# Conditional feed-forward with low-rank experts: first up-projection contracted by halves, its loads reshaped, three matmul groups reordered

## The edit

Up 0 runs the first contraction half of seven tiles in seven PSUM banks, then the second half of the tiles in turn, with `low_in` after the fourth; the eighth tile, whose bank `low_in` uses, comes whole. wi is held by contraction halves and comes in three pieces (128 KB, 384 KB, 512 KB), each an array of its own in memory; a half of x is one unbroken array too. The splits on ScalarE and VectorE follow that order, and both expert `bi` splits go ahead of the low-rank input's. In up 1, the rank matmuls of tiles 0 and 1 go ahead of main tile 5, and hidden tiles 0 and 1 ahead of the last wo split. In up 2 and up 3, main tile 1 and the rank matmuls of tile 0 go ahead of the last `fin` of the down stage.

```diff
--- before.py
+++ after.py
-    PIECES = [(0, 1), (1, 2), (2, 4), (4, 8)]
-
-    SPLITS = [(0, 1), (1, 2), (2, 4), (4, 6), (6, 8)]
-    PIECE_FOR, SPLIT_OF = [0, 1, 2, 3, 3], [0, 1, 2, 2, 3, 3, 4, 4]
+    PIECES = [(wi_a, 0, 0, 2), (wi_b, 0, 2, MF), (wi_c, 1, 0, MF)]
+
+    SPLITS = [(0, 0, 0, 2), (1, 0, 2, 5), (1, 0, 5, MF), (2, 1, 0, 4), (2, 1, 4, MF)]
+    SPLIT_OF = [[0, 0, 1, 1, 1, 2, 2, 2], [3, 3, 3, 3, 4, 4, 4, 4]]
...
-        wi_raw = sb("wi_raw", [P, MF, KD, P])
+        wi_raw = sb("wi_raw", [P, KD, MF, P])
...
-                    sp.dma_start(x_raw[:, k, :], xt[step, :, k, :]).then_inc(x_in[k], 16)
+                    sp.dma_start(x_raw[:, k, :], xt[step, k, :, :]).then_inc(x_in[k], 16)
...
-                a, z = PIECES[i]
-                sp.dma_start(wi_raw[:, a:z, :, :], wit[:, a:z, :, :]).then_inc(wi_in[i], 16)
+                piece, k, a, z = PIECES[i]
+                sp.dma_start(wi_raw[:, k, a:z, :], piece).then_inc(wi_in[i], 16)
...
-            sp.dma_start(x_raw[:, 0, :], xt[0, :, 0, :]).then_inc(x_in[0], 16)
-            load_wi(0)
-            sp.dma_start(x_raw[:, 1, :], xt[0, :, 1, :]).then_inc(x_in[1], 16)
-            load_wi(3)
+            sp.dma_start(x_raw[:, 0, :], xt[0, 0, :, :]).then_inc(x_in[0], 16)
+            load_wi(1)
+            sp.dma_start(x_raw[:, 1, :], xt[0, 1, :, :]).then_inc(x_in[1], 16)
+            load_wi(2)
             sp.wait_ge(ids_in, 16)
...
-            for i in (1, 2):
-                a, z = PIECES[i]
-                act.dma_start(wi_raw[:, a:z, :, :], wit[:, a:z, :, :]).then_inc(wi_in[i], 16)
+            piece, k, a, z = PIECES[0]
+            act.dma_start(wi_raw[:, k, a:z, :], piece).then_inc(wi_in[0], 16)
...
-            split_x(0)
-            for i in range(1, len(SPLITS)):
-                split_wi(i)
-            split_bi(0, 0)
+            split_x(0, 0)
+            split_wi(1)
+            split_wi(2)
+            split_x(0, 1)
+            split_wi(3)
+            split_wi(4)
+            for b in range(PAIR):
+                split_bi(0, b)
             low_part(0)
-            split_bi(0, 1)
-            split_x(1)
+            for k in range(KD):
+                split_x(1, k)
...
             split_wo(0)
             low_part(1)
-            for i in range(1, NG):
-                split_wo(i)
-            for m in range(MF):
+            split_wo(1)
+            split_wo(2)
+            hidden(1, 0)
+            hidden(1, 1)
+            split_wo(3)
+            for m in range(2, MF):
...
             rest_wi(0)
             rest_x(0, 0)
+            rest_wi(1)
+            rest_wi(2)
             rest_x(0, 1)
-            for i in range(1, len(SPLITS)):
-                rest_wi(i)
-            rest_bi(0)
+            rest_wi(3)
+            rest_wi(4)
+            for b in range(PAIR):
+                rest_bi(b)
             rest_low(0)
-            rest_bi(1)
-            rest_x(1, 0)
-            rest_x(1, 1)
+            for k in range(KD):
+                rest_x(1, k)
...
             wo_add(2)
+            hidden_rest(1, 0)
+            hidden_rest(1, 1)
             wo_add(3)
-            for m in range(MF):
+            for m in range(2, MF):
...
+            def up_half(step, m, k):
+                bank = up_bank(step, m)
+                if k == 0:
+                    if step == 0:
+                        if m == MF - 1:
+                            pe.wait_ge(low_lo, 1)
+                    elif step == 1:
+                        if m == 0:
+                            pe.wait_ge(x_lo, 2 * KD)
+                        pe.wait_ge(hid_lo, (1, 2, 3, 4, 5, 6, MF + 1, MF + 2)[m])
+                    else:
+                        if m in (2, 3):
+                            pe.wait_ge(added, (step - 2) * TT + m + 1)
+                        if m >= 4:
+                            pe.wait_ge(hid_lo, step * MF + m - 3)
+                for sw, sx in ((HI, HI), (LO, HI), (HI, LO)):
+                    if step == 0:
+                        split = SPLIT_OF[k][m]
+                        if sw == HI and m == 0:
+                            pe.wait_ge(x_hi if sx == HI else x_lo, k + 1)
+                        if sw == LO:
+                            pe.wait_ge(wi_lo, split + 1)
+                        elif sx == HI and split == 0:
+                            pe.wait_ge(wi0_hi, 1)
+                        elif sx == HI:
+                            pe.wait_ge(wi_hi, split)
+                    nc.tensor.matmul(bank[:, :], wiT[sw][:, k, m, :], xT[sx][step % 2][:, k, :],
+                                     start=(k == 0 and sw == HI and sx == HI), stop=False)
+
             def up_main(step, m):
-                bank = up_bank(step, m)
-                if step == 0:
-                    if m == MF - 1:
-                        pe.wait_ge(low_lo, 1)
-                elif step == 1:
-                    if m == 0:
-                        pe.wait_ge(x_lo, 2 * KD)
-                    pe.wait_ge(hid_lo, (1, 2, 3, 4, 5, 6, MF + 1, MF + 2)[m])
-                else:
-                    if m in (2, 3):
-                        pe.wait_ge(added, (step - 2) * TT + m + 1)
-                    if m >= 4:
-                        pe.wait_ge(hid_lo, step * MF + m - 3)
-                for i, (k, sw, sx) in enumerate((k, sw, sx) for k in range(KD)
-                                                for sw, sx in ((HI, HI), (LO, HI), (HI, LO))):
-                    if step == 0:
-                        if i == 0:
-                            if m == 0:
-                                pe.wait_ge(wi0_hi, 1)
-                            else:
-                                pe.wait_ge(wi_hi, SPLIT_OF[m])
-                        if m == 0 and sw == HI:
-                            pe.wait_ge(x_hi if sx == HI else x_lo, k + 1)
-                        if i == 1:
-                            pe.wait_ge(wi_lo, SPLIT_OF[m] + 1)
-                    nc.tensor.matmul(bank[:, :], wiT[sw][:, m, k, :], xT[sx][step % 2][:, k, :], start=(i == 0), stop=False)
+                for k in range(KD):
+                    up_half(step, m, k)
...
                     turn(step, 3)
                     up_main(step + 2, 0)
+                    up_main(step + 2, 1)
+                    up_lora(step + 2, 0)
...
-            for m in range(5):
-                up_main(0, m)
+            for m in range(MF - 1):
+                up_half(0, m, 0)
+            for m in range(4):
+                up_half(0, m, 1)
             low_in(0)
-            for m in range(5, MF):
-                up_main(0, m)
+            for m in range(4, MF - 1):
+                up_half(0, m, 1)
+            up_main(0, MF - 1)
             for m in range(MF):
                 up_lora(0, m)
             for m in range(4):
@@ -636,9 +656,11 @@
             product(1)
             up_main(1, 4)
             product(2)
+            up_lora(1, 0)
+            up_lora(1, 1)
             up_main(1, 5)
             product(3)
-            for m in range(6):
+            for m in range(2, 6):
...
-                    for m in range(1, MF + 1):
+                    for m in range(2, MF + 1):
...
-    xt = x.reshape(Q, PAIR * S, KD, P).transpose(0, 3, 2, 1)
+    xt = x.reshape(Q, PAIR * S, KD, P).transpose(0, 2, 3, 1)
     xn = x.reshape(Q, PAIR * U, P, D).transpose(0, 2, 1, 3)
-    wit = w["wi"].reshape(MF, P, KD, P).transpose(3, 0, 2, 1)
+    wit = w["wi"].reshape(MF, P, KD, P).transpose(2, 3, 0, 1)
...
-    for name, a in (("xt", xt), ("xn", xn), ("ids", ids), ("wit", wit), ("wot", wot), ("rec_p", rec_p), ("rec_bi", rec_bi),
+    for name, a in (("xt", xt), ("xn", xn), ("ids", ids), ("wi_a", wit[0, :, :2]), ("wi_b", wit[0, :, 2:]), ("wi_c", wit[1]),
+                    ("wot", wot), ("rec_p", rec_p), ("rec_bi", rec_bi),
```

More of the change, by code:

```diff
@@ L18, with conditional_ffn @@
 ALPHA = 2.0
-def conditional_ffn(nc, xt, xn, ids, wit, wot, rec_p, rec_bi, rec_bo, aoc, boc, out):
+def conditional_ffn(nc, xt, xn, ids, wi_a, wi_b, wi_c, wot, rec_p, rec_bi, rec_bo, aoc, boc, out):
     P = 128
-    STEPS, _, KD, T = xt.shape
+    STEPS, KD, _, T = xt.shape
     TT, D = xn.shape[2:]
-    MF = wit.shape[1]
-    F = MF * P
-    E = rec_bi.shape[0]
+    E, _, F = rec_bi.shape
+    MF = F // P
     R = rec_bo.shape[1] // 3
@@ L91, in conditional_ffn @@
         xT = [[sb(f"xT{s}{i}", [P, KD, T], F32R) for i in range(2)] for s in (HI, LO)]
-        wiT = [sb(f"wiT{s}", [P, MF, KD, P], F32R) for s in (HI, LO)]
+        wiT = [sb(f"wiT{s}", [P, KD, MF, P], F32R) for s in (HI, LO)]
         wcat = [sb(f"wcat{s}", [P, MF, WC], F32R) for s in (HI, LO)]
@@ L309, in _, with split_x @@
             act.dma_start(idt[:, :], ids.rearrange("(o n) -> o n", o=1)).then_inc(ids_in, 16)
-            for i in (1, 2):
-                a, z = PIECES[i]
-                act.dma_start(wi_raw[:, a:z, :, :], wit[:, a:z, :, :]).then_inc(wi_in[i], 16)
+            piece, k, a, z = PIECES[0]
```

(39 more changed lines are left out.)

## The program it belongs to

```python
hidden_i = einsum('bsd,fd->bsf', x, wi)
hidden_i += ALPHA * einsum('bsr,fr->bsf', einsum('bsd,rd->bsr', x, common_wi_a), common_wi_b)
hidden_i += _expert_lora(x, expert_ids, experts_wi_a, experts_wi_b)   # the same with the row's own pair
hidden_i = relu(hidden_i)
hidden_o = einsum('bsf,df->bsd', hidden_i, wo)
hidden_o += ALPHA * einsum('bsr,dr->bsd', einsum('bsf,rf->bsr', hidden_i, common_wo_a), common_wo_b)
hidden_o += _expert_lora(hidden_i, expert_ids, experts_wo_a, experts_wo_b)
return x + hidden_o
```

## Where the time went without the edit

| | |
|---|---|
| median of three runs | 127.63 us (126.83 to 127.8) |
| the profiled execution | 127.72 us, its span 125.9 us |
| TensorE busy | 117.1 us, 93% of the span |
| VectorE, ScalarE, GpSimd busy | 45.7, 46.7, 50.7 us |
| chain that ended last | TensorE 85%, DMA 5%, VectorE 3%, ScalarE 3% |

### One profiled run, no edit

How to read it: one execution, slowest core, us unless ns; L and a number is a source line. 1 busy time by engine, 2 the same in 40 slices (tenths; PEclk the granted TensorE clock), 3 DMA queues, 4 the chain that set the end, 5 groups by cost and what they waited for, 6 DMA issues and landing times.

```text
span 125.9 us, 1926 instructions
## 1 busy us (share of the span) xinstructions
PE 117.1 (93%) x728; PEld 105.8 (84%) x728; DVE 45.7 (36%) x85; ACT 46.7 (37%) x96; POOL 50.7 (40%) x65
## 2 busy tenths in 40 slices
PE   6649999999969999999999999999999999999971
PEld 6427888988858999978888999978889999999960
DVE  0238306685649302242444322242446022222221
ACT  3336009892667544231334444123334111111120
POOL 7007703888888637835021737824000020232000
PEclk9975699999999999999999999999999999999999
DMA  3899840699920101113885001115200011101112
GB/s 108 213 366 379 228 158 0 226 376 380 380 111 0 34 0 47 44 42 82 277 294 198 0 3 42 42 42 172 73 0 0 0 34 33 35 30 39 47 42 83
DMA packets 7708, 14.67 MB, mean 116 GB/s; under 512 B 946, under 2 KB 4706, under 8 KB 7570
## 3 DMA queue, kind: packets, MB, share of 16 engines
q1 hardware_dynamic: 7408, 14.14, 32.4%
q10 hardware_dynamic: 290, 0.39, 1.4%
HBM read 12.44 MB, written 2.10 MB: 115 GB/s over the span
## 4 chain that ended last, share of the span: by engine, by line
PE 85%; DMA 5%; DVE 3%; ACT 3%; SPq 1%; issue 1%
PE bank_h L520 28%; PE bank_o L574 19%; PE bank_h L574 19%; DMA x_raw<-in_xt 5%; PE bank_o L520 4%; PE bank_h L541 4%; PE bank_low L531 3%; PE bank_t L581 1%; PE bank_h L589 1%; DVE low_stack L406 1%; PE bank_low L520 1%; PE bank_t L520 1%; ACT low_stack L334 1%; PE bank_t L554 1%; PE bank_o L589 1%
## 5 line engine op out<-in xcount | busy, mean ns | idle before, releaser
L520 PE MATMUL bank_h<-xT,wiT 128*128 128x512 f32 x156 | 43.0, 417 | 4.1 <-ACT xT L321 1.6
L520 PEld LDWEIGHTS bank_h<-xT,wiT 128*128 128x128 f32 x156 | 29.8, 200 | 10.9 <-ACT xT L321 1.9
L574 PE MATMUL bank_h<-wcat,hid 128*128 128x272 f32 x192 | 26.1, 291 | 0.0
L574 PE MATMUL bank_o<-wcat,hid 128*128 128x272 f32 x192 | 25.5, 290 | 0.0
L574 PEld LDWEIGHTS bank_h<-wcat,hid 128*128 128x128 f32 x192 | 24.9, 188 | 0.0
L574 PEld LDWEIGHTS bank_o<-wcat,hid 128*128 128x128 f32 x192 | 24.7, 188 | 0.0
L406 DVE SCALAR_TENSOR_TENSOR hid<-bank_h,hid 128x512 fp32r<-128x512 f32 x26 | 17.2, 687 | 17.6 <-ACT hid L338 17.6
L338 ACT ACTIVATE hid<-bank_h 128x512 fp32r<-128x512 f32 x26 | 14.7, 598 | 19.8 <-PE bank_h L541 19.8
L244 POOL TENSOR_TENSOR bi_stack<-bi_raw,bi_stack 32x1024 fp32r<-32x1024 f32 x6 | 14.3, 2385 | 6.7 <-ACT bi_stack L354 6.7
L406 DVE SCALAR_TENSOR_TENSOR lo_stack<-bank_t,lo_stack 16x128 fp32r<-16x128 f32 x16 | 4.5, 282 | 25.6 <-ACT lo_stack L348 25.6
L348 ACT ACTIVATE lo_stack<-bank_t 96x128 fp32r<-96x128 f32 x16 | 4.3, 272 | 19.6 <-PE bank_t L581 19.6
(11 more groups left out here) (60 smaller groups left out, 104.9 us busy)
## 6 DMA issues: line engine op xcount, KB each, us to landing
bi_raw<-in_rec_bi SPq DMA_DIRECT2D x8, 512.0 KB, 5.8
x_raw<-in_xt SPq DMA_DIRECT2D x8, 256.0 KB, 5.6
x_res<-in_xn SPq DMA_DIRECT2D x4, 512.0 KB, 5.6
out<-o_sb SPq DMA_DIRECT2D x16, 128.0 KB, 1.7
p_raw<-in_rec_p SPq DMA_DIRECT2D x8, 160.0 KB, 5.8
wo_raw<-in_wot SPq DMA_DIRECT2D x1, 1024.0 KB, 6.0
wi_raw<-in_wit SPq DMA_DIRECT2D x1, 512.0 KB, 7.4
bo_raw<-in_rec_bo SPq DMA_DIRECT2D x8, 48.0 KB, 4.1
```

The costliest lines, as they stand in the source:

```text
L520: nc.tensor.matmul(bank[:, :], wiT[sw][:, m, k, :], xT[sx][step % 2][:, k, :], start=(i == 0), stop=False)
L574: last = nc.tensor.matmul(out_bank[t][:, 0:WIN], hid[sh][step % 2][:, m, tok], wcat[sw][:, m, win], start=(m == 0 and i == 0), stop=(m == ...
```

## On the chip

The edit saved 4.3% of the run time.

| | before | after |
|---|---|---|
| median | 127.72 us (126.83 to 128.42, 4 runs) | 121.91 us (121.76 to 123.2, 4 runs) |
| ratio, 95% interval | | 0.957 (0.948 to 0.966) |
| the profiled execution, its span | 127.72, 125.9 us | 121.88, 119.8 us |
| TensorE busy | 117.1 us | 113.6 us |

The kernel became 5.8 us faster; 124.2 us (122.3 to 126.2) had been forecast.

What follows compares the result with a forecast made beforehand. TensorE was taken to bound the kernel. From 127.63 us, 2.4 at the start (1.6 more matmuls, 0.8 clock), 0.6 in up 1 and 0.4 at the final matmuls come off: 124.2 us, range 122.3 to 126.2.

Steps and rivals of the forecast that it cites:

- What bounds the kernel: Whole kernel: TensorE bounds it; the change wins only where TensorE idles or runs at a low clock: start, up 1 gap.
- More matmuls by 9 us: Start: TensorE nearly unbroken from about 6 us, six to nine more matmuls done by 9 us, 1.4 to 2.0, say 1.6 us.
- The clock: Start: the clock still dips, but for a shorter time; of the 2.9 us lost about 0.8 come back.
- Up 1, the second up stage: Up 1: the 1.22 us wait for a hidden tile goes, the first down tile waits some 0.6; net gain 0.6 us.
- The final matmuls: Up 2 and up 3: with a tile more ahead of the final matmul some 0.2 us go, twice: 0.4 us.
- The way to the other side: Start: 384 KB piece lands as late as x, TensorE idles 0.5 us more, clock at 0.50 for 3 us more: 128.6 us.

## Looking back

### Why the prediction was too cautious

The main cause of the 5.8 us: at the start TensorE no longer stands idle 1.62 us for the second half of x, and the clock no longer falls there; before, 13 of the 21 matmuls behind that wait ran at half pace, 427 ns from start to start instead of 227. Of the 6.1 us between the two spans, the start gives 4.8, up 1 0.55 and the final matmuls of up 2 and up 3 0.74.

- **What bounds the kernel: right.** TensorE was busy for 93% of the span and bounded it in its order; the change won at the start and in the gap of up 1, and a little at the final matmuls.
- **More matmuls by 9 us: right, at the top of its range.** The forecast had six to nine more of them, 1.4 to 2.0 us. Twelve were done by 9.1 us instead of three: 9 x 0.227 = 2.0 us.
- **The clock: the step that failed.** The forecast said that the clock "should still dip, since the early idle time stays", and that only 0.8 of the 2.9 us lost to it would come back. In the changed kernel the clock stayed at 1.00 (2.4 GHz) from 4.29 us on, where before it had been at 0.50 (1.2 GHz) from 7.70 to 14.52 us, and the whole 2.9 us came back. The early idle time stayed (0.94 us, before 1.15); what went was the wait for x after it. The difference, 2.1 us, is the largest part of the miss, which is 2.3 us by the medians and 2.7 us by the two traces.
- **That TensorE's own work at the start sets this pace is shown by filling its idle time and by emptying it, under unchanged loads and order.** The changed order with the strided reads of before stood idle 1.34 us before its first real matmul; the clock fell at 7.99 us, and it took 124.02 us. With three useless matmuls more in that time the clock stayed up and it took 122.50 us. The changed kernel with four of its eight warm-up matmuls taken away started its first real matmul at nearly the same time (5.69 against 5.58 us), ran the first twelve in 4.87 us instead of 3.53, and took 123.50 us instead of 121.91; there the clock came up only at 9.60 us. The kernel before with four useless matmuls in the wait for x is weaker evidence: its 21 matmuls took 5.33 us instead of 7.66, but the clock was not up during the wait (it came up at 10.11 us), and by the ratio the kernel gained only 0.8 us.
- **The layout of the loads was not priced at all, and it carries a good part.** With the changed order and the strided reads of before, the kernel took 124.02 us: the first piece of wi landed 0.53 us later, which made the early idle time 1.34 us, and the clock dipped as the forecast had feared. With that idle time filled it took 122.50 us. So unbroken reads are worth about 2.1 us in the changed order, 1.5 of it through the clock and 0.6 by earlier landing. In the order of before, the layout alone brought the median from 127.30 to 125.58 us, with the clock still falling in the trace and runs between 122.72 and 127.6 us. By the medians neither part alone reaches the result.
- **Up 1, the second up stage: right.** Forecast 0.6 us net, with a wait of 0.6 us before the first down tile in place of the 1.22 us; the trace has 0.55 net and a wait of 0.6.
- **The final matmuls: right in kind, too small in size.** Forecast 0.4 us, measured 0.74 (0.36 and 0.38): the forecast let only about half of the gap of 0.38 us ahead of each final matmul go, and nearly all of it went. At up 2 the final matmul now begins 3.07 us after the two main tiles and the rank matmuls ahead of it, which need 3.0. With up 1 and the final matmuls put back together, the kernel took 123.39 us, 1.5 us more than the changed one, which agrees roughly with 0.55 + 0.74.
- **The way to the other side did not come.** The forecast feared that the 384 KB piece of wi would land as late as x had. It landed at 4.93 us, ahead of the 128 KB one, and TensorE did not wait for it.

The Trainium skill, "TensorE: Matmul & The Clock Gate", section "HAM oscillation — how this bites in real kernels", tells of a kernel in which longer waits for loads between stretches of matmuls put the array back to half its clock, so that the next stretch starts slow. The trace of the kernel before agrees: the wait of 1.62 us for x was followed by matmuls 427 ns apart instead of 227.

Open: which amount of idle time is too much, and whether the idle time counts or the matmuls ahead of it; the runs changed both together. Nor is it known why the clock first came up at 4.3 to 5.1 us in five of the traces and at 9.6 to 10.6 us in the other three. One of the late ones had the changed start, eight warm-up matmuls and only 0.85 us idle, and still ran its first twelve matmuls at 444 ns. So the same start can go either way from run to run, and that the changed kernel's did not is in part luck: three of its four runs took 121.76 to 121.95 us, the fourth 123.2.

### What to carry to other kernels

A wait of TensorE early in a kernel is to be priced twice: the wait itself, and the matmuls behind it at half pace (here 1.6 us and 2.9 us). Order the first work so that it needs the fewest bytes and then runs unbroken, lay the first loads out as unbroken arrays, and fill what idle time is left with useless matmuls: in one order here three of them were worth 1.5 us. When a forecast removes the idle time behind a low clock, ask for the whole loss back as the likeliest case, and keep the dip for the range.

### What the runs showed of the hardware

- A granted clock of 1.00 in the views can mean that the trace has no entry of the clock yet. In three executions the first entry is at 9.60, 10.11 and 10.57 us, and until then matmuls went at half pace: 406 and 444 ns on average for a 128x512 matmul in two of them, against 227 ns a few us later. Where there is an entry, it agrees with the pace in all eight traces. Reading the duration of a matmul is the safer way to see the clock. The Trainium skill, "TensorE: Matmul & The Clock Gate", section "Seeing it yourself", warns that the clock events in a trace have been seen to be unreliable; here no entry is wrong, and what misleads is the stretch ahead of the first one.
- The mean granted clock of a run can mislead in the same way. Among the 19 runs of the kernel before, those with a mean of 1.000 took 126.82 us or more, and those with 0.986 took 125.66 to 126.75 us.
- The clock was low at the start of every trace: the warm-up matmuls begin 213 ns apart, and 110 ns apart once it has come up (at 5.07 us with eleven of them).
- The same bytes in the same order of issue landed earlier when x and wi were laid out as unbroken arrays: a 128 KB piece read as 1 KB rows 8 KB apart took 4.2 us from issue to landing, the same piece unbroken 2.9 us; 512 KB read in 4 KB rows took 7.4 and 5.8 us.
